# Mask rows issued behind the split of the last weight in a macaron block (FFN, attention, FFN) on eight cores

### Which function is being tuned?

```python
def _L0_attn_ref(x, Wq_sem, Wk_sem, Wq_geo, Wk_geo, Wv, Wo):
    ...
    q_sem = _split_heads(x @ Wq_sem.T, H)
    k_sem = _split_heads(x @ Wk_sem.T, H)
    q_geo = _rope(_split_heads(x @ Wq_geo.T, H))
    k_geo = _rope(_split_heads(x @ Wk_geo.T, H))
    v = _split_heads(x @ Wv.T, H)
    q = jnp.concatenate([q_sem, q_geo], axis=-1)
    k = jnp.concatenate([k_sem, k_geo], axis=-1)
    scores = jnp.einsum('bhqd,bhkd->bhqk', q, k).astype(jnp.float32) * scale
    causal = jnp.tril(jnp.ones((S, S), dtype=bool))
    scores = jnp.where(causal, scores, jnp.finfo(jnp.float32).min)
    attn = jax.nn.softmax(scores, axis=-1).astype(v.dtype)
    out = jnp.einsum('bhqk,bhkd->bhqd', attn, v)
    ...
def _L0_ffn_ref(x, proj1, proj1_bias, proj2, proj2_bias, gate_w):
    ...
    h = jax.nn.gelu(jnp.einsum('lne,he->lnh', x, proj1) + proj1_bias, approximate=False)
    out = jnp.einsum('lnh,eh->lne', h, proj2) + proj2_bias
    ...
x = L0_attn_x                                                  # 4 x 1024 x 256, 16 heads of 16
x = x + 0.5 * _L0_ffn_ref(_layernorm(x, axis=-1), ...)         # hidden 1024
x = x + _L0_attn_ref(_layernorm(x, axis=-1), ...)
x = x + 0.5 * _L0_ffn_ref(_layernorm(x, axis=-1), ...)
```

### What does the change do?

The step `mask_rows` moves in the list from behind `down 1 3 1` to behind `weight 8`. GpSimd, the only engine that does this step, issues the four transfers there. The code of the steps is the same.

```diff
-    up 1 0, stats 5, norm 5, up 1 1, constants, weight 8, transpose 4, up 1 2, base 2, transpose 5, up 1 3-4,
+    up 1 0, stats 5, norm 5, up 1 1, constants, weight 8, mask_rows, transpose 4, up 1 2, base 2, transpose 5, up 1 3-4,
     qkv 0 0, base 3, parts 0 0, qkv 0 1, up 1 5, qkv 0 2, down 1 0 0, up 1 6, parts 0 1, up 1 7, parts 0 2,
     qkv 0 3, down 1 0 1, down 1 1 0, parts 0 3, down 1 1 1, stats 6, down 1 2 0, load_keys 0 0, down 1 2 1,
-    down 1 3 0, norm 6, load_queries 0 0, down 1 3 1, mask_rows, stats 7, transpose 6, values 0 0,
+    down 1 3 0, norm 6, load_queries 0 0, down 1 3 1, stats 7, transpose 6, values 0 0,
     load_keys 0 1, values 0 1, norm 7, maxima 0 0, load_queries 0 1, transpose 7, maxima 0 1-2, qkv 1 0,
```

### What does the profiler show before the change?

The page is one execution under the profiler, slowest core; times in us unless marked ns, Lnnn a source line. Parts: engine busy times, 40 slices in busy tenths (PEclk is TensorE's granted clock), DMA queues, the critical chain, the costliest instruction groups (busy, mean ns, idle before and its releaser), DMA issues.

```text
span 205.3 us, 3929 instructions; the slowest of 8 cores (202.6 to 205.3 us)
## 1 busy us (share of the span) xinstructions
PE 168.2 (82%) x1536; PEld 133.5 (65%) x1536; DVE 126.1 (61%) x250; ACT 98.7 (48%) x175; POOL 54.9 (27%) x102
## 2 busy tenths in 40 slices
PE   0479999999989910019678999999999999999994
PEld 0268889988869900017553665665756776899994
DVE  1654994969774510005889999998889742075351
ACT  2266753087561210002342655656775779962660
POOL 1337931779443150000242110105010140005000
PEclk9999888999999985556999999999999999999999
DMA  5999200000225499940235596000000000000001
GB/s 163 200 239 343 103 3 0 2 0 5 77 77 88 108 139 144 146 12 0 77 115 128 108 152 121 6 1 3 3 3 1 3 3 3 3 0 26 29 0 51
DMA packets 11066, 13.77 MB, mean 67 GB/s; under 512 B 1864, under 2 KB 9768, under 8 KB 10856
## 3 DMA queue, kind: packets, MB, share of 16 engines
q1 hardware_dynamic: 9816, 13.03, 27.8%
q0 software_dynamic: 1088, 0.49, 3.8%
q10 hardware_dynamic: 144, 0.00, 0.0%
HBM read 11.08 MB, written 2.88 MB: 68 GB/s over the span
## 4 chain that ended last, share of the span: by engine, by line
PE 52%; DVE 15%; issue 12%; DMA 9%; ACT 7%; SPq 4%; POOL 0%; ACTq 0%; DVEq 0%
PE ring L745 15%; PE pv_ps L913 9%; PE bank L894 8%; PE ring L867 8%; DMA x<-in_x 5%; PE bank L745 5%; DVE nmax L705 3%; DVE h L652 3%; DVE res L681 2%; ACT h L539 2%; DMA q_st<-q_parts_d 2%; PE bank L897 2%; ACT g L549 2%; SPq L351 1%; PE ring L871 1%
## 5 line engine op out<-in xcount | busy, mean ns | idle before, releaser
L867 PE MATMUL ring<-k_st,q_st 104*128 104x512 bf16 (+1 forms) x96 | 30.2, 355 | 23.2 <-issue 19.1
L590 ACT ACTIVATE behind_h<-bank 128x1024 f32<-128x1024 f32 (+3 forms) x48 | 37.5, 809 | 15.7 <-PE bank L897 11.2
L745 PE MATMUL ring<-xt,w 128*128 128x512 f32 (+1 forms) x192 | 39.7, 362 | 1.5 <-DVE xt L647 1.5
L707 DVE TENSOR_REDUCE pmax<-ring 128x1 f32<-128x512 f32 (+1 forms) x56 | 36.4, 686 | 3.3 <-PE ring L867 1.6
L745 PEld LDWEIGHTS ring<-xt,w 128*128 128x128 f32 x192 | 31.8, 201 | 6.9 <-DVE w L641 1.9
L867 PEld LDWEIGHTS ring<-k_st,q_st 104*128 104x128 bf16 x96 | 9.4, 99 | 31.6 <-issue 21.5
L652 DVE TENSOR_TENSOR h<-g,h 128x512 fp32r<-128x512 f32 (+1 forms) x32 | 20.9, 672 | 14.2 <-ACT h L539 14.0
L894 PE MATMUL bank<-q_st,k_st 107*128 107x256 bf16 (+3 forms) x192 | 26.4, 246 | 0.0
L745 PE MATMUL bank<-w,h 128*128 128x256 f32 x192 | 25.4, 292 | 1.0 <-DVE h L652 1.0
L705 DVE TENSOR_REDUCE nmax<-ring 128x1 f32<-128x512 f32 (+1 forms) x24 | 15.3, 685 | 17.6 <-PE ring L871 17.4
L745 PEld LDWEIGHTS bank<-w,h 128*128 128x128 f32 x192 | 24.4, 200 | 1.5 <-DVE h L652 1.4
(11 more groups left out here) (88 smaller groups left out, 226.1 us busy)
## 6 DMA issues: line engine op xcount, KB each, us to landing
k_parts_d<-k_parts SPq DMA_DIRECT2D x4, 384.0 KB, 2.6
k_st<-k_parts_d SPq DMA_DIRECT2D x2, 576.0 KB, 8.2
q_st<-q_parts_d SPq DMA_DIRECT2D x12, 96.0 KB, 7.3
x<-in_x SPq DMA_DIRECT2D x4, 256.0 KB, 7.7
stage<-in_w1t SPq DMA_DIRECT2D x4, 256.0 KB, 5.6
stage<-in_w2t SPq DMA_DIRECT2D x2, 512.0 KB, 10.2
q_parts_d<-q_parts SPq DMA_DIRECT2D x4, 192.0 KB, 2.4
k_st<-k_parts_d SPq DMA_DIRECT2D x4, 192.0 KB, 7.0
```

What stands on the lines that cost most here:

```text
L590: nc.scalar.activation(probs[u % PROBS_RING][:, :, 0:w], st_ps[u % 2][:, :, 0:w], ACT.Exp, scale=SCALE).then_inc(exp_done, 1)
L707: nc.vector.tensor_reduce(pmax[:, grp, hs, i - 2, piece], src, axis=AX.X, op=ALU.max).then_inc(max_done, 1)
L745: done = nc.tensor.matmul(out, w(pw), acts(pa), start=first and n == 0, stop=last and n == len(PASSES) - 1)
L867: last = nc.tensor.matmul(dst, q_st[0:ROWS_S, c, GH * grp + hd, P * (i % 2):P * (i % 2 + 1)], k_st[0:ROWS_S, k0 // CH, GH * grp + hd, k0 % ...
```

### What were the times without the change?

| | |
|---|---|
| time, median of 3 runs | 208.76 us (207.48 to 209.1) |
| time of the profiled execution | 207.06 us |
| its span | 205.3 us (cores 202.6 to 205.3) |
| TensorE busy | 168.2 us (82%) |
| VectorE busy | 126.1 us (61%) |
| ScalarE busy | 98.7 us (48%) |
| GpSimd busy | 54.9 us (27%) |

### Faster or slower?

Run time went down by 8.6%.

| | before | after |
|---|---|---|
| time, median of 4 runs | 208.52 us | 190.77 us |
| time of the profiled execution | 207.06 us | 190.68 us |
| its span | 205.3 us (cores 202.6 to 205.3) | 188.9 us (cores 184.3 to 188.9) |
| spans, median of the 8 cores | 204.5 us | 187.3 us |
| mean granted clock of a core | 0.927 to 0.943 | 0.982 to 1.000 |

The ratio is 0.9143, with a 95% interval from 0.909 to 0.9196: the kernel became 17.8 us faster. The other three of after took 190.07, 190.68 and 190.86 us.

The account below looks back on a forecast made before the run. No engine was taken as the bound: TensorE stands still 18.74 us before the first maximum, the mask rows landing last. Gap 18.2 plus clock 2.5, minus 2 and 1, gives 17.7 us: 208.76 becomes 191.1, range 187.5 to 196.

Parts of the forecast that it names:

- The gap closes, up to 18.2 us: TensorE's wait before the first maximum: with mask rows landing before the stacks, it shrinks by up to 18.2 us.
- The transfers take 16.7 to 17.7 us at the new place too: Mask transfers issued by GpSimd from 47.3: same 16.7 to 17.7 us to landing, so there by about 68, before the stacks.
- The clock behind the gap is worth 2.5 us: Stretches 90 to 97 and 97 to 104, at clock 0.65 and 0.83: the half-speed clock should go, priced at 2.5 us.
- GpSimd held by the four issues, 2 us: Residual additions and first key split come later by 2.7 us, which fits idle time, or 7.6, delaying stacks; 2 us taken.
- The stores of the second chunk meet the loads of the other twelve heads, 1 us: Second chunk's stores now also meet those loads, which took 10.5 to 11.7 us to land; a cost of 1 us.
- The two costs, 3 us in the forecast: The subtracted terms: 2 us for GpSimd held by the issues, 1 us for second-chunk stores meeting the twelve heads' loads.
- The way to no gain: GpSimd waits some 17 us at its new place, delaying key and query parts; time near 208; within 1%: 0.02.

### Why was the prediction right?

The forecast was 191.1 us, and 190.77 was measured. The main cause is the one that it named: before, TensorE stood still for 18.7 us because the last of four small mask transfers, issued at 72.17 us, landed at 89.9; with the issue at 49.8 to 52.5 the last was there by 60.4, the first maximum stood 16.3 us closer to the split of the last weight (43.0 to 26.65 us, medians over cores), and at most 1.2 us of wait was left there. The total came out closer than its terms: one step missed, and the misses of four sizes partly cancelled, which is luck.

- **The gap closes, up to 18.2 us.** Right. TensorE's idle time ahead of the first maximum fell from 17.8 us (median over cores, 18.7 on core 0) to none on five cores and 0.3 to 1.2 on three. When only the big loads beside the mask transfers were held back, at the old late place, the gap fell from 18.2 to 9.2 us on core 0, and the kernel took 200.56 us against 209.26. So the 16.3 us had two parts on the median core: 9.6 us of sharing the DMA engines with the big loads and 6.7 us of late issue. The change removes both at once.
- **The transfers take 16.7 to 17.7 us at the new place too.** This step missed: they took 7.0 to 8.5. The figure of before was the price of the traffic beside them, for with the big loads held back they took 7.0 to 8.5 at the old place too. It cost the sum nothing, because 68 us as well as 60 lay ahead of the stacks.
- **The clock behind the gap is worth 2.5 us.** Somewhat too much. In before the granted clock was 0.50 in the gap and 0.65 in the 7 us behind it. With the gap filled by products that nobody reads, it was 1.00, and the way to the first product of `scores` took 19.04 us instead of 20.75 on core 0, 1.7 us less, and cores with an otherwise usual clock had a median span 1.6 us shorter. In the changed kernel that way took 18.7 us instead of 20.9 (medians), and the whole way from the first maximum to the end is 1.95 us shorter (115.25 to 113.3). What was missing is that the clock fell again in this stretch: on the four cores where it stayed at 1.00 the way took 18.2 to 18.5 us, 2.4 to 2.7 less than the median of before, on the other four 18.8 to 20.3. How much of that is the clock alone no run shows. The Trainium skill, page "TensorE: Matmul & The Clock Gate", part 1, calls the throttled clock the default, which activity releases; the trace agrees, with 0.50 where TensorE did nothing and 1.00 where the 60 products ran.
- **GpSimd held by the four issues, 2 us.** The size was somewhat too high, 1.4 us measured, and the path was another. The unexplained wait of 4.89 us ahead of the first issue was 0.72 at the new place, so the hold was 2.66 us of issues and little more. The forecast let a delay of 2.7 vanish in idle time. Instead the hold pushed the residual additions of GpSimd beside another VectorE step, the rotation, which ran 3.01 us instead of 1.01, while the two FFN multiplications beside them in before ran 2.42 us instead of 2.96. On core 0 the third projection started 10.53 us behind the split of the last weight instead of 9.07, so 1.46 later. On every core the first maximum came 1.2 to 1.5 us less close than TensorE's idle time had shrunk. With the four issues put behind the first key split instead, the additions and the rotation were back as before, and the first maximum came 0.1 to 1.5 us closer on five cores but 0.9 to 1.0 later on three, where the mask transfers slowed a store of the keys; the ratio stayed at 0.9143.
- **The stores of the second chunk meet the loads of the other twelve heads, 1 us.** Not seen. On core 0 the loads of the big query stacks landed in a median of 7.3 us instead of 11.0, the mask rows being out of their way, and the stores of the second chunk in 2.5 to 2.6 us, as in before (2.4 to 2.6).

The two costs, 3 us in the forecast, were nearer to 1.4, the clock gave about 2 where 2.5 stood, and TensorE's idle time was 17.8 us on the median core, not the 18.7 of core 0 from which the forecast was read. Ahead of the first maximum 16.3 us were won and behind it 1.95, by medians over the cores, together 18.3; by means it is 17.4, as much as the mean span fell. Forecast were 17.7, and the time fell by 17.8. The total is closer than its terms, because their errors have opposite signs. The way to no gain, GpSimd waiting some 17 us at the new place, did not occur: 0.72 us.

### What carries over to other kernels?

A wait that the profile can only call "issue" in front of a matmul may be a DMA: add issue time and time to landing of each transfer that the instruction waits for, and see which sum ends at its start. Issue small transfers with constant data as soon as their buffer is free, long before the large loads that share the DMA engines, for behind those the same bytes took twice as long. A time to landing read in a crowded stretch is no property of the transfer, and should not be carried to another place. And do not issue them right ahead of a store that the next step needs: with the four issues placed beside the first store of key parts, the second such store took 6.7 and 8.6 us on two cores instead of 2.8.

### What did the runs show of the hardware that was not expected?

- In front of the first of these GpSimd issues stood a wait of 4.89 us in before (3.7 to 4.9 over the cores), 5.11 us on core 0 with the big loads held back, 0.72 with the change, and none with the issues behind the first key split. Each time two packets of the instruction queues (0.02 and 0.01 MB) moved shortly before: at 68.0 to 68.75 us for an issue at 70.11, at 48.0 to 48.75 for one at 49.80, and at 46 to 47 for one at 52.39, where GpSimd was busy until then. In the first case they ran beside the loads of the query stacks. That they are what the issue waits for, and that the loads hold them up, fits these times but was not tried.
- The residual additions of GpSimd (128x256, four of them, 2.83 to 3.74 us) slow the VectorE step beside them: in before two FFN multiplications that then took 2.96 us together, against 1.29 for two such multiplications some 10 us later, and after the change one rotation step that took 3.01 us, against 1.01 us for the same step when the additions lay elsewhere. All eight cores show it (2.99 to 3.01 against 0.99 to 1.01).
- The clock fell without a long gap: on core 0 of after TensorE was busy for 0.59 us of the 2 us from 82 to 84, its longest idle time there was 2.06 us, and the granted clock of 86 to 88 was 0.50:

```profile
82.00:84.00 2.00, 0.59 (x4) 0.11 (x2) 1.21 (x3) 0.95 (x3) 0.03 (x1) 1.00 0.56 186
84.00:86.00 2.00, 1.21 (x8) 0.89 (x9) 2.00 (x5) 1.37 (x3) 0.86 (x1) 0.96 0.06 20
86.00:88.00 2.00, 2.00 (x12) 2.00 (x11) 1.72 (x4) 0.00 (x0) 1.67 (x6) 0.50 0.38 123
```

It was at 1.00 again for 90 to 92, and four of the eight cores had a mean clock of 1.000 over the whole span.
